# Graph kernel: a fifth one-hot block in every fourth chunk of edges, its edge product summed as a fourth part, and 49 node tiles

**Profile.** How to read it: one execution, slowest core, us unless ns; L and a number is a source line. 1 busy time by engine, 2 the same in 40 slices (tenths; PEclk the granted TensorE clock), 3 DMA queues, 4 the chain that set the end, 5 groups by cost and what they waited for, 6 DMA issues and landing times. The chain is left out here.

```text
span 3631.9 us, 70232 instructions
## 1 busy us (share of the span) xinstructions
PE 3383.1 (93%) x25369; PEld 2672.7 (74%) x25369; DVE 3122.1 (86%) x5366; ACT 362.3 (10%) x801; POOL 2712.0 (75%) x2869
## 2 busy tenths in 40 slices
PE   4999999999999999999599999999999999999980
PEld 3777777777777777777477777777777777777760
DVE  7899999988888888889669888888888888888882
ACT  7100000000000000000120000000000000000000
POOL 7677777777777777777767777777777777777775
PEclk8999999999999999999679999999999999999995
DMA  6334343333333333333323333333333333333333
GB/s 197 84 110 120 110 116 115 110 109 110 110 109 110 109 110 109 110 109 110 110 82 109 110 109 110 109 110 109 110 109 110 109 110 109 110 109 110 109 110 104
DMA packets 181235, 402.71 MB, mean 111 GB/s; under 512 B 70407, under 2 KB 75847, under 8 KB 180951
## 3 DMA queue, kind: packets, MB, share of 16 engines
q0 software_dynamic: 92608, 149.11, 19.5%
q1 hardware_dynamic: 88598, 253.26, 19.1%
HBM read 240.54 MB, written 161.61 MB: 111 GB/s over the span
## 5 line engine op out<-in xcount | busy, mean ns | idle before, releaser
L454 POOL DMA_INDIRECT ring<-y_table,meta_sb x2688 | 2547.4, 948 | 840.1 <-issue 816.8
L1052 PE MATMUL psum<-y_parts,search_space 128*128 128x288 bf16 x22400 | 2820.0, 286 | 24.2 <-DVE search_space L773 24.2
L1052 PEld LDWEIGHTS psum<-y_parts,search_space 128*128 128x128 bf16 x22400 | 2199.2, 98 | 556.0 <-DVE search_space L773 24.4
L773 DVE TENSOR_TENSOR search_space<-psum,tile_no 128x6400 bf16<-128x6400 bf16 x448 | 1560.4, 3484 | 0.1
L869 DVE SCALAR_TENSOR_TENSOR ring<-ring,cut 128x96 f32<-128x96 f32 x3135 | 991.8, 316 | 61.7
L844 DVE TENSOR_TENSOR ring<-ring,psum 128x288 f32<-128x288 f32 (+1 forms) x784 | 387.5, 494 | 268.0 <-DMA ring<-y_table,meta_sb 212.2
L1039 PE MATMUL psum<-w_edge_sb,ea 128*128 128x288 f32 (+1 forms) x1568 | 524.1, 447 | 39.7 <-DVE ring L844 37.1
L660 ACT COPY y_and_h<-psum 128x288 f32<-128x288 f32 x448 | 178.8, 399 | 3067.9 <-PE psum L1052 3062.1
L1039 PEld LDWEIGHTS psum<-w_edge_sb,ea 128*128 128x128 f32 x1568 | 263.2, 190 | 164.9 <-DVE ring L844 78.5
L851 DVE TENSOR_REDUCE ring<-y_and_h 128x96 f32<-128x288 f32 x448 | 214.0, 478 | 38.0 <-ACT y_and_h L660 38.0
L1048 PEld LDWEIGHTS psum<-w_edge_sb,ea 128*128 128x128 f32 x896 | 170.8, 191 | 47.4
(11 more groups left out here) (87 smaller groups left out, 304.5 us busy)
## 6 DMA issues: line engine op xcount, KB each, us to landing
maxima<-ring SPq DMA_DIRECT2D x112, 960.0 KB
ea<-ea_t SPq DMA_DIRECT2D x114, 448.0 KB, 4.0
ring<-y_table,meta_sb POOLq DMA_INDIRECT x2688
maxima<-ring SPq DMA_DIRECT2D x112, 384.0 KB
hot_sb<-hot_src SPq DMA_DIRECT2D x114, 256.0 KB
y_table<-y_and_h SPq DMA_DIRECT2D x20, 240.0 KB, 2.4
meta_sb<-meta SPq DMA_DIRECT2D x114, 28.5 KB, 3.5
ring<-x_rows SPq DMA_DIRECT2D x2, 1200.0 KB, 8.9
```

The source lines that it names most:

```text
L454: pool.indirect_dma_start(out=ring_step(slot, j), out_offset=None, in_=y_table[:, :], in_offset=bass.IndirectOffsetOnAxis(ap=meta_sb[:, ha ...
L773: nc.vector.tensor_tensor(wide[:, q, :, :], hot_ids(half).bitcast(bf16)[:, q * P:(q + 1) * P].unsqueeze(1).to_broadcast((P, NODE_TILES, P) ...
L1052: last = nc.tensor.matmul(hot_bank(half, q), wide[:, q, k, :], y_parts[:, k, :, :].rearrange("p s d -> p (s d)"), start=False, stop=k == N ...
```

**Old kernel.**

| what | before |
|---|---|
| time, median of 3 runs (lowest to highest) | 3632.96 us (3629.14 to 3646.97) |
| time of the profiled execution | 3633.69 us |
| its span in the profile | 3631.9 us |
| TensorE matmul busy (share of the span) | 3383.1 us (93%) |
| VectorE busy | 3122.1 us (86%) |
| GpSimd busy | 2712.0 us (75%) |
| ScalarE busy | 362.3 us (10%) |
| GpSimd gathers of y, number, busy, idle before them | 2688, 2547.4 us, 840.1 us (816.8 of it "issue") |
| GpSimd gathers of maxima for the nodes, number, busy | 100, 100.2 us |
| one-hot matmuls, number, busy | 22400, 2820.0 us |
| TensorE's granted clock, mean | 0.968 |

**Computes.**

```python
def _egnn_conv(x, src, dst, edge_attr, W_msg, W_edge, W_root, b):
    msg = x[src] @ W_msg + edge_attr @ W_edge
    agg = jax.ops.segment_max(msg, dst, num_segments=x.shape[0])
    agg = jnp.where(jnp.isneginf(agg), 0.0, agg)
    return agg + x @ W_root + b

# x: (6250, 96) f32; src, dst: (200000,) int32, sorted by dst; edge_attr: (200000, 32) f32
h = jnp.maximum(_layernorm(x, axis=-1), 0.0)
c1 = jax.nn.leaky_relu(_egnn_conv(h, src, dst, edge_attr, W1_msg, W1_edge, W1_root, b1))
c2 = jax.nn.leaky_relu(_egnn_conv(c1, src, dst, edge_attr, W2_msg, W2_edge, W2_root, b2))
return x + c2
```

**Patch.** Four chunks now form a quad, and each loop body treats two chunks at a time with the quad's count carried along. In the fourth chunk of a quad the last step of group 5 is also a one-hot step, so a quad has 17 one-hot blocks and 95 gathers where it had 16 and 96. The edge features of every group are multiplied in one matmul of 384 columns; for a one-hot step the separate 96-column matmul into its bank is gone, ScalarE copies those 96 columns out of the edge bank, and VectorE sums four parts where it summed three. The nodes fill 49 tiles and not 50, so a one-hot block takes 49 matmuls. The node stages of both layers and the update are written out chunk by chunk (nine of 5 tiles, then 4, or 2 and 2) with another order of products and copies. In the head, the measuring of runs moves behind the first two chunks' work of VectorE, fewer row counts stand ahead of the first one-hot block, and some move between the node chunks or behind the first chunk on ScalarE.

```diff
-NODE_CHUNKS = 10
-NODE_TILES = NODE_CHUNK * NODE_CHUNKS
+NODE_TILES = 49
 NODE_ROWS = P * NODE_TILES
+NODE_SIZES = ((5,) * 9 + (4,), (5,) * 9 + (2, 2), (5,) * 9 + (2, 2))
+NORM_TILES = (0, 25, NODE_TILES)
...
-FIND_BEFORE = (13, 4, 1, 3)
+FIND_BEFORE = (13, 4, 1, 2, 2)
 FIND_EACH = 1
-VECTOR_COUNTED = 15
-HOT = {0: 3, 2: 3, 4: 3, 6: 3}
+VECTOR_COUNTED = 14
+HOT = {0: 3, 2: 3, 4: 3, 6: 3, 5: 3}
 HOTS = len(HOT)
+EXTRA = 5
+FEW = HOTS - 1
+QUAD_HOTS = 4 * FEW + 1
+QUADS = CHUNKS // 4
+LAYER_HOTS = QUAD_HOTS * QUADS
...
+def gathers_of(r, g):
+
+    return GROUP - (g in hot_groups(r))
...
-EARLY_SIGNS = SCALAR_FOUND.stop - SCALAR_FOUND.start + EARLY_COLS - VECTOR_COUNTED
+UNDER_SIGNS = SCALAR_FOUND.stop - SCALAR_FOUND.start + ROWS_UNDER - VECTOR_COUNTED
+EARLY_SIGNS = UNDER_SIGNS + EARLY_COLS - ROWS_UNDER
+assert HOTS * NODE_TILES * P // 2 <= ROWS_UNDER * SEARCH
...
-        dst_sb = tile_no[:, :, :].rearrange("p k e -> p (k e)")[:, 0:2 * STEPS].bitcast(i32)
+        dst_sb = sb("dst_sb", [P, STEPS], i32)[:, :]
...
-        hot_parts = y_and_h[:, :, :].rearrange("p a c -> p (a c)")[:, 0:HOTS * 3 * D].rearrange(
+        hot_parts = y_and_h[:, :, :].rearrange("p a c -> p (a c)")[:, 0:HOTS * 4 * D].rearrange(
...
-                body(0, 0)
+                body(0, 0, 0, 0)
                 if after_first:
                     after_first()
-                with eng.Fori(1, ROUNDS) as i:
-                    body(i, i)
+                body(1, 1, 0, 1)
+                with eng.Fori(1, QUADS) as i:
+                    body(2 * i, 2 * i, i, 0)
+                    body(2 * i + 1, 2 * i + 1, i, 1)
...
-                                if HOT.get(g) == j:
+                                if g in hot_in_groups and HOT[g] == j:
...
-                    if (c + 1) * NODE_CHUNK >= EARLY_COLS:
+                for n, half, first, size in NODE_STAGES[layer + 1]:
+                    before = n - FIRST_UPDATE
+                    if before > 1:
+                        pool.wait_ge(updated, before - 1)
+                    if first + size >= EARLY_COLS:
                         pool.wait_ge(agg_rows_ready, 2)
                     pool.nop(nofuse=True)
-                    for k in range(NODE_CHUNK):
-                        row = c * NODE_CHUNK + k
+                    for k in range(size):
                         pool.indirect_dma_start(
                             out=agg[:, half, k * D:(k + 1) * D], out_offset=None, in_=maxima[:, :],
-                            in_offset=bass.IndirectOffsetOnAxis(ap=agg_row[:, row:row + 1], axis=0),
+                            in_offset=bass.IndirectOffsetOnAxis(ap=agg_row[:, first + k:first + k + 1], axis=0),
...
-                        for q in range(HOTS):
-                            hots = HOTS * (2 * m + half) + q + 1
-                            act.wait_ge(hot_ready, hots)
-                            if past(hots - HOTS):
-                                act.wait_ge(hot_msg_ready, hots - HOTS)
-                            nc.scalar.copy(hot_parts[:, q, :], hot_bank(half, q)).then_inc(hot_copied, 1)
-
-                rounds(act, layer, hot_round, (lambda: find_rows(EARLY_COLS, SEARCH_COLS)) if layer == 0 else None)
+                        for place, g in enumerate(hot_groups(r)):
+                            q = hot_block(g)
+
+                            if past(before):
+                                last_use = (before - FEW - (r == 0) + hot_groups((r - 1) % 4).index(g) + 1
+                                            if g in hot_groups((r - 1) % 4) else before)
+                                act.wait_ge(hot_msg_ready, last_use)
+                            act.wait_ge(edge_ready, CHUNK_GROUPS * (2 * m + half) + g + 1)
+                            at = HOT[g] * D
+                            nc.scalar.copy(hot_parts[:, q, 3 * D:4 * D],
+                                           edge_bank(half * CHUNK_GROUPS + g)[:, at:at + D]
+                                           ).then_inc(hot_edge_copied, 1)
+                            act.wait_ge(hot_ready, before + place + 1)
+                            nc.scalar.copy(hot_parts[:, q, 0:3 * D], hot_bank(r, place)).then_inc(hot_copied, 1)
...
             act.wait_ge(throughT_ready, 1)
             nc.scalar.copy(through_cutT[:, :], lastT_ps).then_inc(throughT_copied, 1)
-            nc.scalar.copy(tile_no[:, :, :], tile_row[:, :].unsqueeze(2).to_broadcast((P, NODE_TILES, P))
-                           ).then_inc(tile_no_ready, 1)
-            search_rows(VECTOR_COUNTED, EARLY_COLS)
-            hot_copies(0)
             search_late_rows()
...
+                    if hot:
+                        dve.wait_ge(hot_edge_copied, before + hot_groups(r).index(g) + 1)
...
-                        hot_parts[:, q, :].rearrange("p (s d) -> p d s", s=3),
+                        ring_step(r % 2 * CHUNK_GROUPS + g, HOT[g]),
+                        hot_parts[:, q, :].rearrange("p (s d) -> p d s", s=4),
...
-                    edge_round(0, 0)
-                with dve.Fori(1 - layer, ROUNDS - 1) as i:
-                    edge_round(i, i + ROUNDS * layer)
+                    edge_round(0, 0, 0, 0)
+                    measure_runs()
+                    edge_round(1, 1, 0, 1)
...
-            measure_runs()
-            count_in_first_rows()
+                split_y(*chunk)
+                count_in_rows(max(c - 3, 0), max(c - 2, 0))
+            dve.wait_ge(root_stored, NODES_DONE[0])
+            move_hot_ids(0, 1, 0)
             dve.wait_ge(tile_no_ready, 1)
-            dve.wait_ge(signs_ready, EARLY_SIGNS)
-            dve.wait_ge(root_stored, NODE_CHUNKS)
-            move_hot_ids(0, 1)
-            for q in range(HOTS):
-                build_onehot(q, 0, 1)
+            build_onehot(0, 1)
+            count_in_rows(7, VECTOR_COUNTED)
+            build_onehot(1, 1)
+            dve.wait_ge(signs_ready, UNDER_SIGNS)
+            for g in hot_groups(0)[2:]:
+                build_onehot(hot_block(g), 1)
...
-                            features = ea[:, half, g * P:(g + 1) * P]
-                            own = GROUP * D if g not in HOT else HOT[g] * D
-                            nc.tensor.matmul(edge_bank(slot)[:, 0:own], features, w_edge_sb[:, layer, 0:own],
+                            nc.tensor.matmul(edge_bank(slot), ea[:, half, g * P:(g + 1) * P], w_edge_sb[:, layer, :],
                                              start=True, stop=True).then_inc(edge_ready, 1)
-                            if g not in HOT:
+                            if g not in hot_groups(r):
                                 continue
 
-                            q = list(HOT).index(g)
-                            hots = HOTS * (2 * m + half) + q + 1
-                            if past(hots - 2):
-                                pe.wait_ge(hot_copied, hots - 2)
-                            nc.tensor.matmul(hot_bank(half, q)[:, 0:D], features, w_edge_sb[:, layer, own:own + D],
-                                             start=True, stop=False, skip_group_check=True)
-                            pe.wait_ge(onehot_ready, hots)
+                            q, place = hot_block(g), hot_groups(r).index(g)
+                            hot = hots_before(quad, r) + place
+                            free = hot - 1 if r * FEW + place > 1 else hot - (r * FEW + place == 1) * 2
+                            if past(free):
+                                pe.wait_ge(hot_copied, free)
+                            pe.wait_ge(onehot_ready, hot + 1)
                             for k in range(NODE_TILES):
                                 last = nc.tensor.matmul(
-                                    hot_bank(half, q), wide[:, q, k, :],
+                                    hot_bank(r, place), wide[:, q, k, :],
                                     y_parts[:, k, :, :].rearrange("p s d -> p (s d)"),
-                                    start=False, stop=k == NODE_TILES - 1, skip_group_check=True)
+                                    start=k == 0, stop=k == NODE_TILES - 1)
                             last.then_inc(hot_ready, 1)
...
             def carry_transposes(layer):
+                if layer == 0:
+                    pe.wait_ge(through_ready, 1)
+                    pe.wait_ge(hot_copied, LAYER_HOTS)
+                    nc.tensor.transpose(lastT_ps, through_cut[:, :], ident[:, :]).then_inc(throughT_ready, 1)
+                    pe.wait_ge(throughT_copied, 1)
```

More of the change, by code:

```diff
@@ L29, with list_node_chunks, in_half, agg_landed @@
 NODE_CHUNK = 5
-NODE_CHUNKS = 10
-NODE_TILES = NODE_CHUNK * NODE_CHUNKS
+NODE_TILES = 49
 NODE_ROWS = P * NODE_TILES
+NODE_SIZES = ((5,) * 9 + (4,), (5,) * 9 + (2, 2), (5,) * 9 + (2, 2))
+NORM_TILES = (0, 25, NODE_TILES)
+def list_node_chunks():
+    stages, n = [], 0
+    for sizes in NODE_SIZES:
+        assert sum(sizes) == NODE_TILES
+        firsts = [sum(sizes[:c]) for c in range(len(sizes))]
```

(145 more changed lines are left out.)

298 lines of the change are left out of this document (142 added, 156 removed).

**Outcome.** The edit cost 1.8% of the run time.

The changed kernel takes 3698.84 us (median of 5 runs, 3694.07 to 3727.36) against 3635.04 us for the kernel before (median of 5 runs by now). The ratio of the runs is 1.0185, 95% interval 1.0153 to 1.0218. The profiled execution of the changed kernel took 3727.36 us, 28 us over its median, so its trace shows somewhat more of the loss than a usual run. Its span is 3725.5 us. Part of the excess lies in the head: TensorE's granted clock was 0.50 there from 36 to 87 us, and the first one-hot block began at 84.0 us.

The account below looks back on a forecast made before the run. The prediction took GpSimd's gathers to bound the edge loops, with TensorE close behind. From 3633 us it took 34 us for fewer gathers and 12 us outside the loops, giving 3587 us, range 3565 to 3618.

Parts of the forecast that it names:

- TensorE as close behind, but not the bound: Edge loops: GpSimd sets the pace at 30.0 us a chunk, TensorE needs 29.15; after the change 117 to 119 against 118.9 us a quad.
- The 33 more one-hot matmuls: TensorE, edge loops: 17 x 49 against 16 x 50 one-hot matmuls a quad, at 0.126 us each, adding 4.2 us.
- 2 to 4 us back: TensorE, edge loops: dropping 16 small edge products of at most 0.36 us each was estimated to return this much a quad.
- the expected 34 us: Edge loops: 28 gathers fewer at 1.25 us take 35 us off GpSimd's path, nearly all of it showing; 34 us was taken.
- The forecast's way to the slower side: Edge loops: five-block chunk takes TensorE 34.8 us, others stay at 30.0; 28 x 4.8 less 12 gives 3755 us; slower 0.04.
- the ring of two chunks: Edge loops, in the slower case: the two-chunk ring cannot spread the five-block chunk's 34.8 us, 4.8 us lost 28 times.
- the 2 us assumed: VectorE, edge loops: fourth parts cost some 2 us of about +5 us a quad, within waits for rows of about 8 us.
- the 12 us: Outside the loops: two node gathers fewer (2.5 us), a shorter 9.0 us GpSimd wait and written-out node stages save 12 us.

**Why the prediction was wrong.**

The forecast was 3587 us (3565 to 3618), faster; the kernel takes 3698.84 us, by the ratio of the runs 1.85% slower than before.

**The main cause of the slowdown is the return of TensorE's loop.** The change makes the loop's body four chunks, 17 x 49 + 28 x 2 = 889 matmul records and as many weight loads, where it was two chunks and 444. With this body TensorE stood idle for 1.5 to 3.3 us at 25 of the 26 returns, and at 15 of them its granted clock fell to 0.50 (1.2 GHz) for a few microseconds; in the worst case a block of 49 matmuls then took 8.41 us and not 6.17. With TensorE's rounds written out and nothing else altered the kernel took 3622.49 us: 76 us of the time is the loop. The converse run shows that the body's length does it: the kernel before with only TensorE's loop body doubled took 3674.67 us against 3636.65 us (one run), with such gaps at its returns; its loss lies in the first layer, where the clock fell behind them. In the loops of the kernel before, the instruction queue q8 carried no packet between 1000 and 1500 us; with either long body it carried 36. In the changed kernel every one of the 25 gaps ends 1.6 to 1.8 us after a 16 KB packet of this queue has ended, as where TensorE stood idle from 2142.96 to 2146.29 us and the packet moved from 2143.56 to 2144.51 us.

The Trainium skill, page "Runtime: NRT & Kernel Launch", section "Instruction fetch mechanics", says that a taken branch whose target is not in the window of fetched instructions has to wait for a DMA of the target. The trace agrees: with the long body the gaps stand at the loop's return and end soon after a packet's end, and they are gone, with the packets still flowing (29 in 500 us), when the code is straight.

**The step that failed first: TensorE as close behind, but not the bound.** The forecast put a quad of TensorE at 117 to 119 us against 118.9 us for GpSimd's 95 gathers. The 33 more one-hot matmuls were right: their records start 0.1225 us apart, and 33 x 0.1225 = 4.0 us. The term that was wrong is the "2 to 4 us back" from dropping 16 separate 96-column products. Their records last 0.36 us, but most of that lies over other work or is the columns themselves, and the columns only moved to the merged product. In the kernel before, blocks with two edge groups between them follow each other in 7.45 us (1222.54 to 1229.99), with 50 matmuls:

```profile
1222.54 6.29 PE L1052 MATMUL psum<-y_parts,search_space 128*128 128x288 bf16 x50
1228.67 1.29 PE L1039 MATMUL psum<-w_edge_sb,ea 128*128 128x384 f32 x4
1229.80 0.36 PE L1048 MATMUL psum<-w_edge_sb,ea 128*128 128x96 f32 x2
1229.99 6.29 PE L1052 MATMUL psum<-y_parts,search_space 128*128 128x288 bf16 x50
```

In the written-out kernel with the merged product they follow in 7.29 us (1047.65 to 1054.94), with 49:

```profile
1047.65 6.17 PE L1133 MATMUL psum<-y_parts,search_space 128*128 128x288 bf16 x49
1053.65 1.45 PE L1121 MATMUL psum<-w_edge_sb,ea 128*128 128x384 f32 x4
1054.94 6.17 PE L1133 MATMUL psum<-y_parts,search_space 128*128 128x288 bf16 x49
```

Of the 0.16 us, 0.12 is the tile that is gone and 0.04 the merge. So by its intervals the merge gives 16 x 0.04 = 0.6 us a quad. Two kernels with TensorE's rounds written out, one with the merged product and one with the separate product and three-part sums, differ by 20.8 us in all, 0.74 us a quad. The forecast's 2 to 4 us were some three to five times too much. TensorE's quad is then 3 x (3 x 7.29 + 6.65) for three chunks and 2 x 7.29 + 3 x 6.65 for the one with five blocks, together 120.1 us: just what GpSimd's 96 gathers took before, 120.2 us. That is where the expected 34 us went. (The loops add 76 us on top of that: 3587 + 34 + 76 = 3697.) With TensorE's rounds written out, the kernel took 3622.49 us with the fifth block and 3623.32 us without it.

**The step that was missing: the loop's body.** The forecast counted what engines do per quad and put the doubled body at nothing, although the loop lines of the diff show it; the runs put it at 76 us. Where TensorE has enough time to spare it is nearly free: the changed kernel without its fifth block keeps the long body and took 3625.64 us, since TensorE has 6 us a quad to spare. The fifth block took that spare time away and so exposed the gaps.

**The forecast's way to the slower side named the wrong mechanism.** It had the ring of two chunks unable to spread the crowded chunk, at 3755 us. With TensorE's rounds written out the chunk with five blocks takes 34.5 us by the intervals above, TensorE never waits from 500 to 1000 us, GpSimd goes on at 118.9 us a quad, and TensorE's quad averages 120.1 us: the ring does spread it. The kernel did end on the slower side, but by the loop.

**VectorE was judged rightly, with a term too small.** Its sum over four parts takes 824 ns where the sum over three took 478, so the 17 sums add 17 x 0.346 = 5.9 us a quad and not the 2 us assumed. Still it costs nothing: with TensorE's rounds written out, the kernel with the merged product and four-part sums (3622.49 us, VectorE busy for 482 of 500 us) is faster than the one with the separate product and three-part sums (3643.32 us).

**Outside the loops the 12 us were about right.** Two kernels that are both at GpSimd's pace, the one before and the written-out one without the fifth block, differ by 3635.65 - 3623.32 = 12 us, which is the head, the node stages and the 49 tiles. Their traces differ by 14.1 us: 7.0 of it in the first layer's gathers, where the wait of 9.0 us had stood, 3.1 before the first gather and 3.3 between the layers.

**What to carry to other kernels.**

When a change makes a hardware loop's body longer, look at the instruction queue's packets inside the loop, before and after: a body that ran without any and then shows them can leave a gap at each return, which costs time where that engine sets the pace, and on TensorE it can cost a second time through the clock. To see whether a gap is a wait for code, look for a packet of the instruction queue in it, whatever releaser the profile names. Price the removal of a small matmul by the interval between its neighbours with and without it, never by the busy time of its record. And where two engines are within 3% of each other, a trade from one to the other gains only until they meet, and uses up the slack that hid other costs.

**What the runs showed of the hardware that was not expected.**

- The loop of 444 matmuls and as many weight loads ran with no instruction packets in 500 us; those of 888 or 889 streamed their code throughout, 36 packets and 0.59 MB in 500 us. Straight code streams too (29 packets) and then shows no gap at all. The gaps of the loop end 1.6 to 1.8 us after an instruction packet has ended.
- At a return with 3.33 us of idle time in a loop otherwise busy the granted clock dropped from 1.00 to 0.50, and the block behind it took 8.41 us instead of 6.17. The length of the gap alone did not decide it: at one return the clock fell with a gap of 1.89 us, at another it stayed at 1.00 with one of 2.98 us. The Trainium skill, page "TensorE: Matmul & The Clock Gate", section "HAM oscillation — how this bites in real kernels", describes such a loop, in which the wait of each iteration makes the next start at the lower clock; this trace agrees for 15 of the 26 returns.
- VectorE's sum over a strided innermost axis grew from 478 ns to 824 ns when the parts went from three to four, 72% more for a third more elements.
- A releaser that the profile names can be wrong for a gap in the instruction stream: 54.4 us of TensorE's idle time were put down to VectorE's additions in the changed kernel, and none from 1000 to 1500 us once the loop was written out.
